# Attention inner loop: 132-column masked matmuls, plain sums in the same four accumulator banks, one column pair per pass split by exclusive-or

**Trace summary.** One profiled execution on the slowest core, in us unless ns is written; L12 is line 12 of the kernel. 1 busy time (PEld: TensorE's weight loads), 2 busy tenths in 40 slices (PEclk: granted clock), 3 DMA queues, 4 the chain that ended last, 5 costly groups with the idle time before them and its releaser, 6 DMA issues.

```text
span 1778.0 us, 62877 instructions
## 1 busy us (share of the span) xinstructions
PE 1292.5 (73%) x24571; PEld 1081.3 (61%) x24571; DVE 1431.3 (81%) x6174; ACT 900.0 (51%) x1363; POOL 403.9 (23%) x776
## 2 busy tenths in 40 slices
PE   0964699999999999115876966866866867767635
PEld 0553699999999999102544654644644745645534
DVE  3565577787787787686699998999989999999963
ACT  0655787777777885133343533534424425426202
POOL 0010000000000000610253533523524424425330
PEclk9975799999999999655667976877778877778767
DMA  6789221121121210411000000000000000000000
GB/s 161 127 193 249 97 83 43 43 82 44 43 82 43 69 57 4 130 40 50 1 1 2 13 13 1 12 8 5 12 1 13 13 1 12 13 1 13 12 1 19
DMA packets 36352, 80.48 MB, mean 45 GB/s; under 512 B 7514, under 2 KB 26509, under 8 KB 35980
## 3 DMA queue, kind: packets, MB, share of 16 engines
q1 hardware_dynamic: 27544, 53.27, 8.7%
q0 software_dynamic: 3744, 22.14, 6.6%
q10 hardware_dynamic: 4820, 1.85, 0.4%
HBM read 85.22 MB, written 13.95 MB: 56 GB/s over the span
## 4 chain that ended last, share of the span: by engine, by line
DVE 23%; PE 12%; POOL 7%; issue 5%; ACT 4%; DVEq 0%; POOLq 0%; DMA 0%; ACTq 0%
DVE f_oa L1463 5%; PE f_psb L1236 4%; PE f_pss L1145 3%; DVE f_idx L1407 2%; POOL f_ecand L1557 2%; POOL f_cand L1557 2%; PE f_psb L1226 2%; DVE f_zr L1396 2%; DVE f_wob L1460 2%; DVE f_idx L1402 2%; DVE f_ob L1461 2%; DVE f_top L1400 2%; DVE f_top L1392 2%; ACT f_qT L1285 1%; DVE f_ob L1459 1%
## 5 line engine op out<-in xcount | busy, mean ns | idle before, releaser
L518 ACT ACTIVATE g_amask<-yT,g_nv 128x1664 fp8e4<-128x1664 f32 x256 | 410.7, 1671 | 103.5 <-PE g_acc L623 96.0
L1226 PE MATMUL f_psb<-f_wob,f_oa 92*128 92x32 f16 x1664 | 92.5, 188 | 200.2 <-DVE f_oa L1463 176.0
L623 PE MATMUL g_acc<-g_xo,g_amask 128*128 128x66 f16 x6656 | 229.1, 195 | 3.6 <-DVE g_amask L579 3.0
L562 DVE TENSOR_SCALAR g_dmask<-yT,g_nv 128x1664 fp8e4<-128x1664 f32 x160 | 166.4, 1083 | 72.7 <-PE g_acc L623 72.6
L623 PEld LDWEIGHTS g_acc<-g_xo,g_amask 128*128 128x128 fp8e4 x6656 | 215.9, 98 | 4.2 <-issue 4.1
L1226 PEld LDWEIGHTS f_psb<-f_wob,f_oa 92*128 92x128 f16 x1664 | 90.0, 104 | 204.0 <-DVE f_oa L1463 178.6
L615 PE MATMUL g_full<-g_xo,adjT 128*128 128x66 f16 x5408 | 200.1, 193 | 16.7 <-issue 8.7
L615 PEld LDWEIGHTS g_full<-g_xo,adjT 128*128 128x128 fp8e4 x5408 | 179.6, 97 | 17.7 <-issue 9.6
L623 PE MATMUL g_acc<-g_xo,g_dmask 128*128 128x66 f16 x4160 | 142.4, 195 | 5.6 <-issue 5.6
L579 DVE SCALAR_TENSOR_TENSOR g_amask<-g_amask,adjT 128x832 uint32<-128x832 uint32 x128 | 130.5, 1019 | 14.9 <-ACT g_amask L518 14.6
L623 PEld LDWEIGHTS g_acc<-g_xo,g_dmask 128*128 128x128 fp8e4 x4160 | 134.1, 98 | 6.0 <-issue 6.0
(11 more groups left out here) (253 smaller groups left out, 2949.0 us busy)
## 6 DMA issues: line engine op xcount, KB each, us to landing
yT<-in_adj POOLq DMA_DIRECT2D x25, 831.8 KB, 11.1
g_xo<-scratch_x SPq DMA_DIRECT2D x16, 858.0 KB, 5.9
yT<-scratch_u SPq DMA_DIRECT2D x16, 832.0 KB, 4.5
scratch_x<-wqT SPq DMA_DIRECT2D x8, 429.0 KB, 12.0
scratch_x<-downT SPq DMA_DIRECT2D x8, 429.0 KB, 13.6
f_x<-scratch_x SPq DMA_DIRECT2D x26, 128.0 KB, 2.2
out<-f_x SPq DMA_DIRECT2D x25, 128.0 KB, 1.7
p_xs<-in_x SPq DMA_DIRECT2D x3, 768.0 KB, 8.1
```

Of the source, the lines that this page charges most:

```text
L518: ins = s_.activation(buf[n][:, c, :], ub[s], ACT.Sign, bias=nv[s][:, UNIT * j + c:UNIT * j + c + 1], scale=-1.0, saturate=False)
L562: ins = v.tensor_scalar(buf[n][:, c, :], ub[s], nv[s][:, UNIT * j + c:UNIT * j + c + 1], 2.0, ALU.is_gt, ALU.mult, saturate=False)
L623: last = t_.matmul(acc[s][:, b, at * XA:(at + 1) * XA], buf[n][:, c, it * P:(it + 1) * P], xo[s][:, :, col, part * HA:(part + 1) * HA], st ...
L1226: last = t_.matmul(bank[:].rearrange("p (b m g) -> p b m g", b=EB, g=QUAD)[:, :, m, :], oa[:, at // QUAD].rearrange("p a g -> p (a g)"), w ...
```

**Starting point.**

- median of 3 runs: 1793.21 us (1785.85 to 1798.10)
- the profiled execution: time, span: 1779.81 us, 1778.0 us
- TensorE matmul busy: 1292.5 us, 73% of the span
- TensorE weight load busy: 1081.3 us, 61%
- VectorE busy: 1431.3 us, 81%
- ScalarE busy: 900.0 us, 51%
- GpSimd busy: 403.9 us, 23%

**Task.**

```python
h = (x @ W_w.T + W_b).reshape(Bn, H, D)
s_src = einsum('bhd,d->bh', h, a_src); s_dst = einsum('bhd,d->bh', h, a_dst)
e = leaky_relu(s_src[:, None, :] + s_dst[None, :, :], negative_slope=0.2)
e = where(adj[:, :, None] == 0, -1e9, e)
attn = softmax(e, axis=1)
h_prime = einsum('ijh,jhd->ihd', attn, h)      # then elu, residual, layer norm, experts
```

**Modification.** The adjacency byte becomes minus two (in `packs` and `pack`) and the factor of D negative, so that the plain sum (-2)(-D) and the masked sum 2(-D) add up to (A - M)·D in one accumulator. `full` is dropped; `acc` has four banks of three row tiles, with 132 columns each (B high and low, D high and low), and the 13th row tile lies at the ends of the last two banks. A masked matmul takes all 132 columns at once for 12 of the 13 row tiles, and two of 66 for the last one; the plain matmul of 66 adds into the D part. In one unit of a pass (the third of VectorE's) an exclusive-or of the mask and the adjacency bytes gives the other side directly, and the unit is 52 matmuls of 66 columns with no plain ones. The combination of a pass is three parts instead of five: two reductions over high and low halves, two products, one sum. The loops of the SyncE, ScalarE and VectorE programs are written out pass by pass, and waits there have no empty instruction behind them.

```diff
+SPLIT = (2,)
-COMBINE = (1, 2, 3, 4, 5)
+COMBINE = (1, 2, 3)
...
-                v.tensor_scalar(packs, pairs[:, 0], 64.0, None, ALU.mult).then_inc(pk_done, 1)
+                v.tensor_scalar(packs, pairs[:, 0], 192.0, None, ALU.mult).then_inc(pk_done, 1)
                 dve.wait_ge(pk_done, 1)
-                v.scalar_tensor_tensor(pack[:], pairs[:, 1], 16384.0, packs, ALU.mult, ALU.add).then_inc(pk_done, 1)
+                v.scalar_tensor_tensor(pack[:], pairs[:, 1], 49152.0, packs, ALU.mult, ALU.add).then_inc(pk_done, 1)
...
-                v.tensor_scalar(dexp[:], dexp[:], SCALE, None, ALU.mult).then_inc(scaled, 1)
+                v.tensor_scalar(dexp[:], dexp[:], -SCALE, None, ALU.mult).then_inc(scaled, 1)
...
-        PER = 7
-        NB = 2
+        PER = 3
+        NB = 4
+        WIDE = PER * NB
         XA = 2 * HA
         ub = keep.ub
         nv = [sb(f"g_nv{s}", [P, T]) for s in range(2)]
-
-        xo = [sb(f"g_xo{s}", [P, 2, T, 2 * HA], FP16) for s in range(2)]
-        comb = [sb(f"g_comb{k}", [P, HT, HA]) for k in range(2)]
+        xo = [sb(f"g_xo{s}", [P, 2, T, XA], FP16) for s in range(2)]
+        comb = sb("g_comb", [P, HT, 2, HA])
...
+        rest32 = [keep.rest(k).bitcast(U32).rearrange("p (c i) -> p c i", c=UNIT) for k in range(2)]
+        rest = [keep.rest(k).bitcast(FP8).rearrange("p (c i) -> p c i", c=UNIT) for k in range(2)]
         acc = [pb(f"g_acc{s}", [P, NB, 512]) for s in range(2)]
-        full = [pb(f"g_full{s}", [P, NB, 512]) for s in range(2)]
...
+        in_two = [not by_act[n] and order[n] % BY_DVE in SPLIT for n in range(2 * NU)]
+        pieces = [sum(in_two[0:n]) for n in range(2 * NU)]
+        splits = [2 * NU * r + n for r in range(PASSES // 2) for n in range(2 * NU) if in_two[n]]
...
-                with act.Fori(0, PASSES // 2) as r:
-                    for n in range(2 * NU):
-                        s, j = n // NU, n % NU
+                for p in range(PASSES):
+                    s = p % 2
+                    for j in range(NU):
+                        n = s * NU + j
                         if j == 0:
-                            act.wait_ge(loaded[s], 48 * (r + 1))
+                            act.wait_ge(loaded[s], 48 * (p // 2 + 1))
                         if by_act[n]:
 
-                            hold(act, free, 2 * NU * r + before[n] + 1 + CREDIT)
+                            act.wait_ge(free, 2 * NU * (p // 2) + before[n] + 1 + CREDIT)
...
+                def combine(p, part):
+                    half, h, s = p // H, p % H, p % 2
+                    its = slice(half * HT, (half + 1) * HT)
+                        dve.wait_ge(free, CREDIT + NU * (p + 1))
+                        v.tensor_reduce(comb[:, 0:WIDE].rearrange("p (b t) k d -> p b (t k) d", t=PER),
+                                        acc[s][:, :, 0:PER * 2 * XA].rearrange("p b (m a d) -> p b m d a", a=2, d=HA), AX.X, ALU.add).then_inc(evac, 1)
+                        v.tensor_reduce(comb[:, WIDE], acc[s][:, NB - 2:NB, PER * 2 * XA:PER * 2 * XA + XA].rearrange("p k (a d) -> p k d a", d=HA),
+                                        AX.X, ALU.add).then_inc(evac, 1)
+                        dve.wait_ge(evac, 2 * p + 6)
+                        v.tensor_tensor(comb[:, :, 0], comb[:, :, 0], bc(keep.a[:, h, its], HA), ALU.mult).then_inc(step, 1)
+                        v.tensor_tensor(comb[:, :, 1], comb[:, :, 1], bc(keep.c[:, h, its], HA), ALU.mult).then_inc(step, 1)
+                        dve.wait_ge(step, 3 * p + 2)
+                        v.tensor_tensor(keep.adjd[:, its, h, :], comb[:, :, 0], comb[:, :, 1], ALU.add).then_inc(step, 1)
...
+                for p in range(PASSES):
+                    half, s = p // H, p % 2
+                    for j in range(NU):
+                        n = s * NU + j
                         if j == 0:
+                            dve.wait_ge(loaded[s], 48 * (p // 2 + 1))
                         if j + 1 < NU and not by_act[n + 1]:
+                            make(p, n + 1)
                         bits, edges = buf[n][:].bitcast(U32), keep.adj32(half, UNIT * j, UNIT)
                         if by_act[n]:
+                            dve.wait_ge(signs, 2 * A1 * (p // 2) + order[n] + 1)
                             v.scalar_tensor_tensor(bits, bits, 1, edges, ALU.logical_shift_right, ALU.bitwise_and).then_inc(ready, 1)
                         else:
+                            dve.wait_ge(made, 2 * D1 * (p // 2) + order[n] + 1)
+                            last = v.tensor_tensor(bits, bits, edges, ALU.bitwise_and)
+                            if in_two[n]:
+                                last.then_inc(masked, 1)
+                            else:
+                                last.then_inc(ready, 1)
+                        if j in COMBINE and p:
+                            combine(p - 1, COMBINE.index(j))
+                        if in_two[n]:
+                            nth = len(SPLIT) * 2 * (p // 2) + pieces[n]
+                            dve.wait_ge(masked, nth + 1)
+                            if nth >= 2:
+                                dve.wait_ge(free, CREDIT + splits[nth - 2] + 1)
+                            v.tensor_tensor(rest32[nth % 2], bits, edges, ALU.bitwise_xor).then_inc(ready, 1)
+                for part in range(3):
+                    combine(PASSES - 1, part)
...
+                def add(s, it, k, weights, moving, first=False, cols=XA):
+                    b, at = (it // PER, it % PER * 2 * XA + k * XA) if it < WIDE else (NB - 2 + k, PER * 2 * XA)
+                    return t_.matmul(acc[s][:, b, at:at + cols], weights, moving, start=first, stop=False, skip_group_check=True)
+                def plain(p, s, col):
+                    for it in range(HT):
+                        add(s, it, 1, keep.adj8(col, p // H * HT + it), xo[s][:, 1, col, :], first=col == 0 and it < WIDE and it % PER == 0)
+                def both(s, n, c, col):
+                    for it in range(HT):
+                        w = buf[n][:, c, it * P:(it + 1) * P]
+                        if it < WIDE:
+                            last = add(s, it, 0, w, xo[s][:, :, col, :], cols=2 * XA)
+                        else:
+                            for k in range(2):
+                                last = add(s, it, k, w, xo[s][:, k, col, :])
+                    return last
+                def split(s, n, c, col):
+                    for it in range(HT):
+                        for k, m in enumerate((buf[n][:], rest[pieces[n] % 2])):
+                            last = add(s, it, k, m[:, c, it * P:(it + 1) * P], xo[s][:, k, col, :])
+                    return last
                 for p in range(PASSES):
-                    half, s = p // H, p % 2
+                    s = p % 2
                     for j in range(NU):
                         n = s * NU + j
                         if j == 0:
                             pe.wait_ge(loaded[s], 48 * (p // 2 + 1))
                             pe.wait_ge(evac, 2 * p + 2)
+                        if not in_two[n]:
+                            for c in range(UNIT):
+                                plain(p, s, UNIT * j + c)
+                        pe.wait_ge(ready, NU * p + j + 1)
                         for c in range(UNIT):
-                            col = UNIT * j + c
-                            for it in range(HT):
-                                b, at = it // PER, it % PER
-                                t_.matmul(full[s][:, b, at * XA:(at + 1) * XA], keep.adj8(col, half * HT + it), xo[s][:, 1, col, :],
-                                          start=(col == 0 and at == 0), stop=col == T - 1, skip_group_check=True)
-                        hold(pe, ready, NU * p + j + 1)
-                        for c in range(UNIT):
-                            col = UNIT * j + c
-                            for it in range(HT):
-                                b, at = it // PER, it % PER
-                                for part in range(2):
-                                    last = t_.matmul(acc[s][:, b, at * XA:(at + 1) * XA], buf[n][:, c, it * P:(it + 1) * P],
-                                                     xo[s][:, :, col, part * HA:(part + 1) * HA], start=(col == 0 and at == 0 and part == 0),
-                                                     stop=(col == T - 1 and part == 1), skip_group_check=True)
+                            last = (split if in_two[n] else both)(s, n, c, UNIT * j + c)
                         last.then_inc(free, 1)
...
+            keep.rest = lambda n: yT[1][:, n, 0:HN]
```

More of the change, by code:

```diff
@@ L465, in attention @@
         nv = [sb(f"g_nv{s}", [P, T]) for s in range(2)]
-        xo = [sb(f"g_xo{s}", [P, 2, T, 2 * HA], FP16) for s in range(2)]
-        comb = [sb(f"g_comb{k}", [P, HT, HA]) for k in range(2)]
+        xo = [sb(f"g_xo{s}", [P, 2, T, XA], FP16) for s in range(2)]
+        comb = sb("g_comb", [P, HT, 2, HA])
```

(55 more changed lines are left out.)

**Effect.** The kernel now needs 3.5% less time.

The changed kernel takes 1728.84 us (median of four runs, 1719.20 to 1730.43) against 1791.59 us for the kernel before (median of four, 1785.85 to 1798.10): ratio 0.9645, 95% interval 0.9599 to 0.9690. The traced execution took 1729.07 us with a span of 1727.3 us.

A forecast was written before the change was run, and what follows sets the result against it. The prediction took TensorE's matmuls to bound the attention: 43 us saved over 16 passes, plus a few us from thinner stalls, less some 6 us for stalls behind late masks, giving 1753 us, between 1736 and 1778.

The forecast's parts named there:

- 43 us from the time of the matmuls: Attention on TensorE: a pass falls from 31.2 to 28.5 us, 2.7 us less, 43 us over 16 passes.
- the term for the stalls: Attention on TensorE: fewer weight loads should thin out its short stalls, worth a few us.
- The 6 us for late masks: Attention: some 6 us taken off for stalls, as the split unit lacks plain matmuls to cover a late mask.
- TensorE bounds the attention, before and after: Attention: TensorE's matmuls are busy 97.4 us of 100 at full clock, so a pass costs what its matmuls cost.
- A 132-column matmul should take its 55 ns: Joined masked matmuls on TensorE: the 3.3 ns above a short one's columns is weight-load time, hidden by longer streaming.
- the forecast's worst case: Strongest no-gain case: 132-column matmul costs 61.6 ns, pass 30.4 us, VectorE stalls TensorE; about 1798 us (within 1%: 0.13).
- the stretch at half clock: TensorE at clock 0.51: 52 matmuls took 54.4 ns each, read as 66 columns at 1.2 GHz and nothing more.
- the estimate that it stays just behind TensorE: VectorE's mask making: of 4.7 us slack a pass, 2.7 go to the shorter pass, 1.0 to the exclusive-or.

**Why the prediction was wrong, though its direction was right.**

The forecast was 1753 us, between 1736 and 1778, some 40 us faster: 43 us from the time of the matmuls, a few from TensorE's short stalls, and 6 taken off for late masks. Measured were 1728.8 us, 62.8 us faster.

The main cause is that TensorE, the limit of the attention, has 700 matmuls a pass instead of 1014: they take less time, and with fewer instructions TensorE's stalls are gone. With the 132-column matmuls alone put back as two of 66 (988 a pass), the changed kernel took 1754.7 instead of 1728.8 us: 25.9 of the 62.8 us. In the trace of that run, the slowest of its five executions, 17 us of the longer attention were the matmuls and 16 us were stalls. Of the other 36.9 us, the exclusive-or unit saves 26 matmuls a pass, some 12.6 us at 30.4 ns each (an estimate); writing out the attention's loops alone made the old kernel 16 us faster; what is left, the shorter combination on VectorE among it, was not tried alone.

The step that failed is the term for the stalls: a few us were forecast, 14 to 21 measured by the traces. Three other terms were off. The matmuls gave 31 us, not 43. The 6 us for late masks did not arise. And the written-out loops, which the forecast put at nothing without a reason, moved time behind the attention. The first two errors work against each other, so it is partly luck that the forecast missed by no more than 24 us.

- **TensorE bounds the attention, before and after: right.** It was busy 97.4% of a stretch of 100 us at full clock before and 99.7% after.
- **"A 132-column matmul should take its 55 ns": wrong.** The forecast held the time above the columns for that of a weight load, which longer streaming would hide. The matmul took about 57.5 ns; it does not cost two short ones, 61.6 ns, either, which was the forecast's worst case. Columns at 2.4 GHz are 55.0 ns for 132 and 27.5 for 66, and the short one takes 30.4: some 2.5 to 3 ns come on top of either. They do not hide behind longer streaming, as I had read from the stretch at half clock, where they are not to be seen. The matmuls of a pass fell from 31.1 us (the spacing of the passes in the old kernel without loads) to 29.2, so 31 us over 16 passes, not 43. The addition accounts for nearly all of the difference: 288 such matmuls a pass x 2.5 ns x 16 passes are 11.5 us. The Trainium skill, "TensorE: Matmul & The Clock Gate", section "Wait — 56ns, not 53.3ns?", gives N / 2.4 GHz plus about 2.5 ns for each matmul at the full clock and no such addition at the half one; 57.5 ns for 132 columns agrees, and 54.4 ns for 66 at half clock does too.
- **"Thin out TensorE's short stalls, worth a few us": right that they shrink, wrong in reason and size.** This is the largest miss. The forecast laid the stalls to weight loads. The runs show TensorE waiting for instructions while the operands of the next pass are loaded. It stood still 14.8, 15.2 and 21.6 us in three traced executions of the old kernel, about once a pass, some 6 us behind the issue of that load; in the changed kernel it is 0.8 us. Each stall ends 1.2 to 1.6 us after a 16 KB packet of instructions landed, most of them late: over 5 us after the one before, where 3.8 is usual. The stalls go altogether, not in proportion to the instructions. With the loads left out, the old stream had none, no packet was more than 4.9 us behind the one before, and the old kernel was 23.2 us faster; with the instructions back in the new kernel, 16.7 us returned. The Trainium skill, "Runtime: NRT & Kernel Launch", section "Instruction fetch mechanics", says that instructions are refilled in 16 KiB blocks and that the cost is mostly hidden. The profile's larger instruction queue, 149 packets and 2.44 MB before, agrees on the block, and the smaller queue's packets of 8,192 bytes do not; with loads beside the fetch, 14.8 to 21.6 us were not hidden.
- **"Some 6 us for stalls" of TensorE behind a late mask: wrong.** No wait of TensorE for VectorE was left after the first unit. VectorE went to 92% busy, and its wait for free mask buffers fell from 67.4 to 12.6 us; the estimate that it stays just behind TensorE was right, and the reserve against it was not needed. The exclusive-or, which takes the plain matmuls out of one unit in 13, earns its place: without it the traced attention was 10.9 us longer and the kernel's median 6.1 us higher (with overlapping intervals), and VectorE's freed time bought nothing.
- **Not foreseen: the experts, which the diff does not touch.** Writing out the attention's loops and dropping its empty instructions, with all else as before, made the old kernel 16 us faster, with TensorE's stalls unchanged. The trace has nine turns of the experts' loop 10.6 us shorter, where a 1.4 us wait of VectorE in each turn is gone, and 6.5 to 8.4 us less from the attention's end to the span's. The changed kernel lost the same wait, and its nine turns are 7.5 us shorter. Why the wait goes is open.

The sum by traces: the three traced executions of before average 1784.9 us, 55.8 us above the changed one. The attention accounts for 52.4 of them (525.8 to 473.4 us), 14 to 21 as stalls and 31 as matmuls, with a few us that no view lists; what lies behind it for 3.4, the 7.5 us of the experts' loop having been given back in part elsewhere there. The medians of the timed runs differ by 7 us more. Longer stalls in the untraced executions of before could be the reason, since the traced ones differ by their stalls; it was not shown.

**What to carry to other kernels.**

Where a matmul takes a fixed time above its columns, join matmuls that share their weights, and price the joined one with that time in full. Before counting on a rate of short matmuls, look for idle time without a releaser behind each large load: fewer instructions, or fewer bytes loaded beside them, may remove it altogether. After a change of loop structure, compare the later stages too, since their time can move without any change to them, and trace the kernel before more than once if its executions differ.

**What the runs showed of the hardware.**

- At a granted clock of 1.00, a matmul of 66 columns took 30.4 ns and one of 132 about 57.5; at the half clock, one of 66 took 54.4, its columns at 1.2 GHz and no more.
- TensorE's stalls of 0.2 to 3.0 us came, but for 0.8 us in all, only with both a dense instruction stream (two instructions each 31 ns) and loads of 858 and 832 KB beside it.
- All 70 of these stalls ended 1.2 to 1.6 us after a 16,384-byte packet of instructions landed. With the dense stream, packets usually started 3.8 us apart; beside the loads it was up to 7.6 us, and without the loads at most 4.9.
- A loop of VectorE had a wait of 1.4 us in every turn, or none, with the same instructions in it, depending on how the stage ahead of it was written. Each such wait ended 1.2 to 1.4 us after an 8,192-byte packet of instructions landed.
